# A decoder layer on eight cores: ScalarE's trip to another table, the second half's B and C pieces and the early in-projections change places

## The chip, the cores and the metric

The kernel runs as one program on the 8 cores of one Trainium2 chip. The batch has two sequences of 512 tokens. Each core takes one sequence and, at the end, 128 of its tokens: core `batch*4 + own` writes the output block `own` of its sequence. The cores do not talk to each other. The metric is the device time in microseconds (us) of the slowest core.

Each core has five engines with queues of their own: TensorE (PE) for matmuls, VectorE (DVE), ScalarE (ACT) for activation functions, GpSimd (POOL), and SyncE (SP), which issues the DMAs here. They meet only at semaphores.

## The reference, cut to what matters

```python
x = layernorm(x + L0_attn(x))      # a selective scan (Mamba mixer); this is where the change lies
x = layernorm(x + L0_xattn(x))     # cross attention to 77 context tokens, 16 heads
x = layernorm(x + L0_ffn(x))       # routed self attention, then 8 routed experts

def L0_attn(x):                    # x: 512 x 128 per sequence; D_INNER 256, D_STATE 16, DT_RANK 64
    xs, res = split(x @ W_in)                       # "in-projections", 256 columns each
    u       = silu(conv1d(xs, conv_k, 4 taps, causal) + conv_b)
    dt_raw, Bm, Cm = split(u @ W_x)                 # 64, 16 and 16 columns
    delta   = clip(softplus(dt_raw @ W_dt + b_dt), 0.001, 0.1)
    dA      = exp(delta * -exp(A_log))              # one decay for each channel, state and token
    dBu     = delta * u * Bm
    h_t     = dA_t * h_{t-1} + dBu_t ;  y_t = sum over the 16 states of h_t * C_t
    return ((y + u * D) * silu(res)) @ W_out
```

## The kernel before, in words

Channels lie on the 128 partitions (two groups of them, `HV` = 2), tokens along the free dimension. The mixer is worked in two halves of 256 tokens. In each half the 16 states are taken in 8 pairs, so there are 16 **units** `u` = 0 to 15; unit 8 is the first of the second half.

**Prologue.** SP issues the loads in one written order (lines 359 to 377). PE transposes x, projects it (`project_in(hf, branch, ...)`, L416: branch 0 is xs, branch 1 is z, the `res` of the reference), and convolves (`convolve`, L429, 16 matmuls for a half). ACT applies Silu (`conv_out`, L1361) and gives `uT`. PE projects that to dt, B and C (`project_dbc`, L439); DVE copies dt out (`take_dt`, L954) and splits B and C into three bf16 pieces each, whose sum is the float (`take_bc`, L960 to L963), so that a bf16 matmul with a selecting matrix (`sel32`) can spread one state's row over all partitions without loss. Softplus is `log(1 + exp(.))`: ACT does the exponential (`dt_exp`, L1367) and the logarithm (`dt_log`, L1372), DVE caps the argument and makes a correction term (`cap`, L968, L971), and `step_sizes` (L985 to L995) gives `delta` and `du = delta * u`.

**The scans.** For each unit DVE multiplies `du` with the spread B row (`scan_input`, L1033, "dBu" below) and runs the recurrence along the tokens (`scan`, L1059, 1024 elements in one instruction). ACT makes the unit's four decays (`decays`, L1418), takes the spread C row out of PSUM (`c_take`, L1437) and copies the last state for the second half (`carry_out`, L1430). POOL multiplies the states with C (`products`, L1641), and PE adds the products up by a matmul with the identity (`add_states`, L524). PE also spreads B three units ahead and C two units ahead (L498, L509). Each engine has a loop over the 16 units, written out by hand, and the extra work of the second half is set between units by `if u == ...`: this alone sets the order on each engine.

**The second half's preparation** stands inside the first half's scans. At `u == 2` ACT leaves the table with Exp and Ln for the one with Silu: `second_half` (L1398 to L1405) loads the Silu table, does `conv_out` for half 1 and Silu on both z, waits for PE's `project_dbc(1)`, copies dt out, and loads the Exp and Ln table again. `dt_exp(1)` follows at `u == 3`, `dt_log(1)` at `u == 5`. DVE does `cap(1)` after scan 3, `take_bc(1)` after scan 4 and `step_sizes(1)` after scan 6; POOL does two halves of the softplus correction (L1705, L1709) in between.

A scan waits for its decays, for its dBu and, through the two buffers of `states`, for the product and the carry of two units before:

```python
            dve.wait_ge(s["dbu_done"], u + 1)
            dve.wait_ge(s["decay_ready"], Q * (u + 1))
            ...
                dve.wait_ge(s["prod_done"], u - 1)
```

After the scans come the cross attention, the routers, attention over the sequence and the experts; there the chain of waits goes from engine to engine. Nothing of that part is changed.

## Time and profile before

| what | value |
|---|---|
| median of 3 runs (lowest, highest) | 173.17 us (173.07, 173.5) |
| the profiled execution | 172.72 us |
| its span on the slowest core (core 3), first to last instruction | 170.9 us |
| spans of the 8 cores | 167.6 to 170.9 us |
| mean granted TensorE clock of the 8 cores | 0.924 to 0.961 of full |
| busy share of the span on core 3: PE, DVE, ACT, POOL | 77%, 70%, 44%, 40% |
| share of the chain that ended last: DVE, PE, issue, ACT, POOL, DMA | 36%, 31%, 11%, 9%, 6%, 4% |

The profiled execution's time is 1.8 us more than its slowest span; that is what lies around the instructions. Three stretches can be told apart on core 3: the prologue up to the first dBu (24.4 us), the scans up to 93.6 us, in which DVE is hardly ever idle, and the rest, a chain through all engines. Times in rows are us from the span's start.

### The profile page before, as it was taken

To read this page: it belongs to the slowest core of one execution; us is meant where nothing else is said; L and a number is where in the kernel's file an instruction comes from. 1 tells how busy PE (TensorE), PEld (TensorE's weight loads), DVE (VectorE), ACT (ScalarE), POOL (GpSimd) and SP (SyncE) were. 2 spreads that over 40 slices of the span, in tenths; PEclk is the share of its full clock that TensorE was granted. 3 is DMA by queue.
4 is the path that set the end of the run, shared out by engine and by line. 5 is a ranking of instruction groups with operands and counts; after the bars stand their busy time and mean duration, and the time that the engine had idled before them with its cause. 6 is when DMAs were issued, how large, how long until landed. Compare 5 with 4: busy or idle time off the path is not lost.

```text
span 170.9 us, 2348 instructions; the slowest of 8 cores (167.6 to 170.9 us)
## 1 busy us (share of the span) xinstructions
PE 132.4 (77%) x807; PEld 85.7 (50%) x807; DVE 120.2 (70%) x218; ACT 74.5 (44%) x166; POOL 68.2 (40%) x67
## 2 busy tenths in 40 slices
PE   7569994579959559679677779778799699999960
PEld 6357682325323222255223267447468478876650
DVE  0258699957999989999999992993693755025373
ACT  0005889787953784553702046464502112170310
POOL 1035104996939456654767410062035700000321
PEclk9957998589978987999999999999999969999997
DMA  3899980000000000000000000000000000000000
GB/s 94 224 245 224 256 224 1 0 0 2 2 0 0 0 0 0 0 0 4 2 0 0 0 0 4 0 2 4 0 2 4 0 0 0 4 0 0 0 0 17
DMA packets 9518, 5.62 MB, mean 33 GB/s; under 512 B 840, under 2 KB 9173, under 8 KB 9506
## 3 DMA queue, kind: packets, MB, share of 16 engines
q1 hardware_dynamic: 9506, 5.47, 12.5%
q8 instruction: 6, 0.10, 0.2%
q14 instruction: 6, 0.05, 0.1%
HBM read 5.40 MB, written 0.07 MB: 32 GB/s over the span
## 4 chain that ended last, share of the span: by engine, by line
DVE 36%; PE 31%; issue 11%; ACT 9%; POOL 6%; DMA 4%; SPq 1%; DVEq 1%; POOLq 0%; ACTq 0%
DVE states L1059 13%; DVE ps L1033 7%; DMA x<-in_x 4%; PE ps L788 4%; PE ps L798 4%; PE ps L429 3%; ACT decay L1418 3%; PE ps L439 2%; PE ps L681 2%; PE ps L779 2%; POOL prod L1641 2%; POOL soft L1641 1%; DVE xs_max L1144 1%; PE ps L894 1%; PE ps L524 1%
## 5 line engine op out<-in xcount | busy, mean ns | idle before, releaser
L524 PE MATMUL ps<-prod,const 128*128 128x512 f32 x60 | 32.8, 674 | 2.9 <-POOL prod L1641 2.8
L1641 POOL TENSOR_TENSOR prod<-states,c_rep 128x1024 f32<-128x1024 f32 x10 | 23.7, 2370 | 18.1 <-DVE states L1059 16.4
L1059 DVE TENSOR_TENSOR_SCAN states<-decay,ps 128x1024 f32<-128x1024 f32 x11 | 25.1, 2286 | 4.0 <-ACT carry L1430 2.8
L1652 POOL TENSOR_TENSOR rstd<-var_eps,minus_half 128x2 f32<-128x2 f32 (+1 forms) x6 | 3.9, 654 | 52.8 <-DVE var_eps L1092 52.8
L1033 DVE TENSOR_TENSOR ps<-du,ps 128x1024 f32<-128x1024 f32 x16 | 19.6, 1228 | 1.0
L1418 ACT ACTIVATE decay<-delta,neg_a 128x255 f32<-128x255 f32 x44 | 18.6, 496 | 0.6 <-DVE delta L993 0.6
L524 PEld LDWEIGHTS ps<-prod,const 128*128 128x128 f32 x60 | 11.6, 210 | 14.6 <-issue 9.8
L498 PE MATMUL ps<-bc_parts,sel 96*128 96x256 bf16 x32 | 6.5, 287 | 12.0 <-DVE ps L1033 12.0
L1641 POOL TENSOR_TENSOR prod<-states,late 128x1024 f32<-128x1024 f32 x5 | 11.8, 2350 | 8.6 <-DVE states L1059 8.5
L498 PEld LDWEIGHTS ps<-bc_parts,sel 96*128 96x128 bf16 x32 | 2.6, 98 | 22.5 <-issue 22.0
L1059 DVE TENSOR_TENSOR_SCAN states<-late,ps 128x1024 f32<-128x1024 f32 x5 | 11.4, 2286 | 0.7 <-DVE ps L1041 0.6
L1437 ACT ACTIVATE c_rep<-ps 128x512 f32<-128x512 f32 x11 | 6.5, 592 | 9.1 <-PE ps L509 9.1
L429 PE MATMUL ps<-xsT,conv_k 128*128 128x256 f32 x32 | 9.9, 472 | 0.0
L798 PEld LDWEIGHTS ps<-w_v,prod 128*128 128x128 f32 x64 | 9.0, 209 | 0.6 <-issue 0.2
L788 PE MATMUL ps<-prod,w_k 128*128 128x256 f32 x32 | 9.3, 414 | 0.0
L798 PE MATMUL ps<-w_v,prod 128*128 128x128 f32 x64 | 9.2, 294 | 0.0
L1418 ACT ACTIVATE late<-delta,neg_a 128x255 f32<-128x255 f32 x20 | 8.5, 497 | 0.0
L429 PEld LDWEIGHTS ps<-xsT,conv_k 128*128 128x128 f32 x32 | 7.7, 249 | 1.4
L1271 DVE TENSOR_TENSOR prod<-nT,ps 128x512 f32<-128x512 f32 x8 | 5.4, 682 | 4.2 <-PE ps L779 4.2
L404 PE MATMUL ps<-pick_bf,ident_bf 128*128 128x512 bf16 x30 | 8.3, 379 | 0.0
L1484 ACT ACTIVATE xp<-xp 128x1232 f32<-128x1232 f32 x4 | 4.9, 1228 | 6.8 <-DVE xp L1155 6.8
L509 PE MATMUL ps<-bc_parts,sel 96*128 96x256 bf16 x32 | 6.7, 294 | 1.1 <-ACT late L1437 1.1
(246 smaller groups left out, 261.7 us busy)
## 6 DMA issues: line engine op xcount, KB each, us to landing
w<-in_L_ffn_w SPq DMA_DIRECT2D x2, 512.0 KB, 7.4
conv_k<-in_L_attn_conv_k SPq DMA_DIRECT2D x1, 512.0 KB, 4.9
w_k<-in_L_ffn_k_proj SPq DMA_DIRECT2D x1, 512.0 KB, 6.9
w_v<-in_L_ffn_v_proj SPq DMA_DIRECT2D x1, 512.0 KB, 8.8
w_q<-in_L_ffn_q_proj SPq DMA_DIRECT2D x1, 512.0 KB, 9.1
w_o<-in_L_ffn_o_proj SPq DMA_DIRECT2D x1, 512.0 KB, 7.7
const<-in_consts SPq DMA_DIRECT2D x1, 258.0 KB, 5.7
x<-in_x SPq DMA_DIRECT2D x2, 128.0 KB, 4.4
```

Source lines behind the costliest of these rows:

```text
L404: pe.matmul(bank(at), ident_bf[:], pick_bf[:].rearrange("p k t -> p (k t)"), start=True, stop=True)
L429: mm = pe.matmul(ps[:, conv_bank(hf, g), conv_col(hf, g):conv_col(hf, g) + TH], conv_k[:, t, P * g:P * g + P], xsT[:, g, TH * hf + t:TH * ...
L498: mm = pe.matmul(ps[:, u % 2, TH * i:TH * (i + 1)], sel32[:, 2 * m + i, :], bc_parts[:, hf, :], start=True, stop=True)
L509: mm = pe.matmul(ps[:, C_BANK, TH * i:TH * (i + 1)], sel32[:, NS + 2 * m + i, :], bc_parts[:, hf, :], start=True, stop=True)
L524: mm = pe.matmul(bank(y_bank(hf)), ident, products_of[u][:, HV * i:HV * (i + 1), :], start=(m == 0 and i == 0), stop=(m == PAIRS - 1 and i ...
L788: mk = pe.matmul(ps[:, K_BANKS[hf], 0:TH], w_k[:, e, :], xe[:, g % 4, i, :], start=(e == 0), stop=(e == E - 1), skip_group_check=True)
L798: mv_ = pe.matmul(ps[:, V_BANKS[hf], P * k:P * (k + 1)], xe[:, g % 4, i, P * k:P * k + P], w_v[:, e, :], start=(e == 0 and k == 0), stop=( ...
L1033: dve.tensor_tensor(d_bu.rearrange("p (n h) t -> p n h t", n=2), du[:, hf].unsqueeze(1).to_broadcast([P, 2, HV, TH]), halves_of(u % 2).uns ...
L1059: dve.tensor_tensor_scan(states[:, u % 2].rearrange("p q t -> p (q t)"), decay[u % 3].rearrange("p q t -> p (q t)"), d_bu.rearrange("p q t ...
L1418: act.activation(decay[u % 3][:, q, 1:], delta[:, hf, h, 1:], ACT.Exp, scale=neg_a[:, h, n:n + 1]).then_inc(s["decay_ready"], 1)
L1437: act.activation(c_rep[u % 3].rearrange("p n t -> p (n t)"), bank(C_BANK), ACT.Copy).then_inc(s["crep_ready"], 1)
L1641: pool.tensor_tensor(products_of[u].rearrange("p (n h) t -> p n h t", n=2), states[:, u % 2].rearrange("p (n h) t -> p n h t", n=2), c_rep ...
```

## The change

1. **In-projections.** PE runs z of half 0, xs of half 1 and z of half 1 right after the transposes of x's second half, ahead of the first convolution. Before, xs of half 1 stood behind the convolution, and both z behind `project_dt(0)`. x's second half is loaded ahead of `conv_k`. z has other PSUM banks.
2. **Silu of z.** ACT loads the Silu table at the start and applies Silu to z straight from PSUM there. Two copies of z and two Silu inside the scans go.
3. **Half 1's xs** is copied by DVE, not by ACT.
4. **The detour** (`second_half`) moves from `u == 2` to `u == 4`, holds only the two `conv_out`, a table load on each side and one copy of all 96 rows of dt, B and C (`dbc_sb`), which now waits behind the second table load. `dt_exp(1)` and the C take of unit 4 come a unit later, behind the decays of unit 5. `project_dbc(1)` and `project_dt(1)` stand together at `u == 2` on PE.
5. **Half 1's B and C pieces** are made by POOL from `dbc_sb` (`second_bc`) behind product 3, not by DVE from PSUM behind scan 4.
6. `cap(1)` stands between dBu 5 and scan 5 on DVE, not behind scan 3. POOL's two parts of the softplus correction both stand behind product 4.
7. The cross attention's mask pieces (six operations on one partition) go from DVE's prologue to POOL, behind the first `delta`; `context_keys` goes on POOL from behind product 1 to behind product 8.

ScalarE from unit 1 on before the change (`decay` and `late` are the three buffers of decays, `late` and `c_rep` those of C; `soft` holds the softplus parts):

```order
L1418 ACTIVATE decay<-delta,neg_a 128x255 x4
L1437 ACTIVATE c_rep<-ps 128x512
L1418 ACTIVATE late<-delta,neg_a 128x255 x4
L1430 ACTIVATE carry<-states 128x4
L1398 ACT_TABLE_LOAD
L1361 ACTIVATE uT<-ps,small 128x256 x2
L1356 ACTIVATE zT<-zT 128x512 x2
L1404 ACTIVATE dt_raw<-ps 64x256
L1405 ACT_TABLE_LOAD
L1418 ACTIVATE decay<-delta,neg_a 128x255 x4
L1437 ACTIVATE late<-ps 128x512
L1437 ACTIVATE c_rep<-ps 128x512
```

ScalarE from unit 3 on in the changed kernel:

```order
L1403 ACTIVATE decay<-delta,neg_a 128x255 x4
L1422 ACTIVATE c_rep<-ps 128x512
L1415 ACTIVATE carry<-states 128x4
L1403 ACTIVATE decay<-delta,neg_a 128x255 x4
L1415 ACTIVATE carry<-states 128x4
L1385 ACT_TABLE_LOAD
L1349 ACTIVATE uT<-ps,small 128x256 x2
L1388 ACT_TABLE_LOAD
L1390 ACTIVATE dbc_sb<-ps 96x256
L1403 ACTIVATE late<-delta,neg_a 128x255 x4
L1415 ACTIVATE carry<-states 128x4
L1355 ACTIVATE soft<-ps,small 128x256 x2
```

Before, the detour lies between the decays of units 2 and 3; now it lies between those of units 4 and 5, without the two Silu on `zT`, and the exponential (`soft`) follows behind the decays of unit 5.

PE's start before (`xsT` is the convolution's input):

```order
L416 MATMUL ps<-xT,w_in 128x256 x2
L409 MATMUL ps<-const,x 128x128 x2
L429 MATMUL ps<-xsT,conv_k 128x256 x8
L416 MATMUL ps<-xT,w_in 128x256 x2
L439 MATMUL ps<-uT,w_x 96x256 x2
L470 MATMUL ps<-sim_sq,ones 128x16
L448 MATMUL ps<-dt_raw,w_dt 128x256 x2
L416 MATMUL ps<-xT,w_in 128x256 x2
```

PE's start in the changed kernel:

```order
L419 MATMUL ps<-xT,w_in 128x256 x2
L412 MATMUL ps<-const,x 128x128 x2
L419 MATMUL ps<-xT,w_in 128x256 x6
L432 MATMUL ps<-xsT,conv_k 128x256 x8
L442 MATMUL ps<-uT,w_x 96x256 x2
L476 MATMUL ps<-sim_sq,ones 128x16
L454 MATMUL ps<-dt_raw,w_dt 128x256 x2
```

All four in-projections now stand ahead of the convolution, and `project_dbc` (L439, now L442) follows it directly. (A float matmul of these rows is two in the trace.)

GpSimd from product 3 to product 5 in the changed kernel; before, one operation on `soft` stood behind product 3 and one behind product 5, and nothing on `bc_parts`:

```order
L1642 TENSOR_TENSOR prod<-states,c_rep 128x1024
L1691 CAST bc_parts<-dbc_sb 32x256
L1693 TENSOR_TENSOR bc_rest<-dbc_sb,bc_parts 32x256
L1695 CAST bc_parts<-bc_rest 32x256
L1697 TENSOR_TENSOR bc_parts<-bc_rest,bc_parts 32x256
L1642 TENSOR_TENSOR prod<-states,c_rep 128x1024
L1726 TENSOR_TENSOR soft<-soft 128x512
L1730 TENSOR_TENSOR soft<-soft 128x512
L1642 TENSOR_TENSOR prod<-states,late 128x1024
```

Four operations on 32 partitions have come in front of product 4, and both on `soft` stand in front of product 5.

The diff, cut to its core:

```diff
@@ SP @@
             sp.dma_start(w_in[:], a["L0_attn_W_in"]).then_inc(ld["win"], 16)
+            sp.dma_start(x[:, 1], halves_in(1)).then_inc(ld["x1"], 16)
             sp.dma_start(conv_k[:], a["L0_attn_conv_k"].rearrange("k i o -> i k o")).then_inc(ld["conv"], 16)
             sp.dma_start(small[:], a["small"]).then_inc(ld["conv"], 16)
-            sp.dma_start(x[:, 1], halves_in(1)).then_inc(ld["x1"], 16)
@@ PE @@
             project_in(0, 0, xs_bank(0), "xs_psum0")
             x_transposes_in(1)
+            project_in(0, 1, z_bank(0), "z_psum")
+            project_in(1, 0, xs_bank(1), "xs_psum0")
+            project_in(1, 1, z_bank(1), "z_psum")
             pe.wait_ge(ld["conv"], 32)
             pe.wait_ge(s["fills_ready"], 5)
             convolve(0)
-            project_in(1, 0, xs_bank(1), "xs_psum0")
...
-                if u == 0:
+                if u == 2:
                     project_dbc(1)
-                if u == 1:
                     project_dt(1)
@@ DVE @@
             x_take(1)
+            conv_input(1)
...
-            link(dve.tensor_copy(mask_f[:], mask_i[:]))
...
                 scan_input(u)
+                if u == 5:
+                    cap(1)
                 scan(u)
-                if u == 3:
-                    cap(1)
-                if u == 4:
-                    take_bc(1)
                 if u == 6:
                     step_sizes(1)
@@ ACT @@
+            act.preload_act_table_set("silu_and_others")
+            gate_branch(0)
+            gate_branch(1)
             act.wait_ge(ld["conv"], 32)
             conv_out(0, 0)
             conv_out(0, 1)
...
-            act.wait_ge(s["xs_psum0"], HALVES)
-            act.activation(xsT[:, :, TAPS - 1 + TH:TAPS - 1 + 2 * TH], halves_of(xs_bank(1)), ACT.Copy).then_inc(s["xs_ready"], 1)
             dt_exp(0)
-            z_take(0)
             dt_log(0)
-            z_take(1)
...
                 conv_out(1, 1)
-                gate_branch(0)
-                gate_branch(1)
+                act.preload_act_table_set("natural_log_exp_and_others")
                 act.wait_ge(s["dbc_psum"], HALVES)
-                act.activation(dt_raw[:, 1, :], ps[0:DTR, dbc_bank(1), 0:TH], ACT.Copy).then_inc(s["dtraw_ready"], 1)
-                act.preload_act_table_set("natural_log_exp_and_others")
+                act.activation(dbc_sb[:], ps[0:96, dbc_bank(1), 0:TH], ACT.Copy).then_inc(s["dtraw_ready"], 1)
...
-                if u == 3:
-                    c_take(2)
-                if u != 2:
+                if u == 5:
+                    act.wait_ge(s["scan_done"], 4)
+                    carry_out(3)
+                    dt_exp(1)
+                    c_take(4)
+                if u != 4:
                     c_take(u)
...
-                if u == 2:
+                if u == 4:
                     second_half()
-                if u == 3:
-                    dt_exp(1)
@@ POOL @@
+            def second_bc():
+
+                rows = dbc_sb[DTR:96, :]
+                pool.wait_ge(s["prod_done"], 4)
+                pool.wait_ge(s["dtraw_ready"], HALVES)
+                pool.tensor_copy(bc_parts[64:96, 1, :], rows).then_inc(s["parts_done"], 1)
...
+            pool.wait_ge(s["delta_ready"], 1)
+            mask_pieces()
...
-                if u == 1:
+                if u == PAIRS:
                     context_keys()
...
                 if u == 3:
+                    second_bc()
+                if u == 4:
...
                     pool.tensor_tensor(r_dt[:, 1], e_dt[:, 1], r_dt[:, 1], ALU.subtract).then_inc(s["w_ready"], 1)
-                if u == 5:
+                if u == 4:
```

## Rows read from the trace of the kernel before

**Rows 1.** Span and mean granted clock of each core.
```profile
core 2: 169.9 us, clock 0.951
core 3: 170.9 us, clock 0.924
```
**Rows 2.** Chain that ended last, core 3: start us, us, what.
```profile
3.20 6.64 DMA x<-in_x
...
10.58 5.87 PE ps L429 x16
16.45 0.86 PE ps L416 x4
17.31 0.88 PE ps L439 x4
...
32.11 2.04 PE ps L439 x4
```
**Rows 3.** DVE in order of time, core 3: start, us, form, [idle before].
```profile
24.35 1.23 DVE L1033 TENSOR_TENSOR ps<-du,ps 128x1024 f32<-128x1024 f32 x1
...
28.00 1.23 DVE L1033 TENSOR_TENSOR ps<-du,ps 128x1024 f32<-128x1024 f32 x1
...
39.35 2.29 DVE L1059 TENSOR_TENSOR_SCAN states<-decay,ps 128x1024 f32<-128x1024 f32 x1 [2.81 <-ACT carry L1430]
...
45.91 0.42 DVE L960 CAST bc_parts<-ps 32x256 bf16<-32x256 f32 x1
...
47.74 1.23 DVE L1033 TENSOR_TENSOR ps<-du,ps 128x1024 f32<-128x1024 f32 x1
...
60.08 1.23 DVE L1033 TENSOR_TENSOR ps<-du,ps 128x1024 f32<-128x1024 f32 x1
```
**Rows 4.** Core 3's stretches: length, busy PE PEld DVE ACT POOL, PEclk, DMA, GB/s.
```profile
8.00:9.00 1.00, 0.00 (x0) 0.00 (x0) 0.00 (x0) 0.00 (x0) 0.00 (x0) 0.76 0.95 274
...
11.00:12.00 1.00, 1.00 (x4) 0.81 (x3) 1.00 (x3) 0.00 (x0) 1.00 (x2) 0.50 0.94 252
```
**Rows 5.** PE in order of time, core 5.
```profile
6.07 1.10 PE L416 MATMUL ps<-xT,w_in 128*128 128x256 f32 x4 [0.16 <-DVE xT L944]
...
9.73 3.62 PE L429 MATMUL ps<-xsT,conv_k 128*128 128x256 f32 x16
```
**Rows 6.** PE in order of time, core 2.
```profile
6.55 2.08 PE L416 MATMUL ps<-xT,w_in 128*128 128x256 f32 x4 [0.55 <-DMA w_in<-in_L_attn_W_in]
9.85 0.69 PE L409 MATMUL ps<-const,x 128*128 128x128 f32 x2 [1.22 <-DMA x<-in_x]
10.33 5.05 PE L429 MATMUL ps<-xsT,conv_k 128*128 128x256 f32 x16
```
**Rows 7.** DVE in order of time, core 2.
```profile
23.27 1.23 DVE L1033 TENSOR_TENSOR ps<-du,ps 128x1024 f32<-128x1024 f32 x1
```
**Rows 8.** ACT in order of time, core 3.
```profile
29.92 1.28 ACT L1398 ACT_TABLE_LOAD   x1
31.22 0.84 ACT L1361 ACTIVATE uT<-ps,small 128x256 f32<-128x256 f32 x2
...
40.02 0.84 ACT L1367 ACTIVATE soft<-ps,small 128x256 f32<-128x256 f32 x2 [0.80 <-PE ps L448]
40.75 1.69 ACT L1418 ACTIVATE decay<-delta,neg_a 128x255 f32<-128x255 f32 x4
```
**Rows 9.** PE in order of time, core 3.
```profile
39.91 1.98 PE L524 MATMUL ps<-prod,const 128*128 128x512 f32 x4
```
**Rows 10.** POOL in order of time, core 3.
```profile
30.29 2.94 POOL L1629 TENSOR_TENSOR sim_rn<-sim_ss,minus_half 128x16 f32<-128x16 f32 x1
...
38.17 2.35 POOL L1641 TENSOR_TENSOR prod<-states,late 128x1024 f32<-128x1024 f32 x1
42.07 2.56 POOL L1641 TENSOR_TENSOR prod<-states,c_rep 128x1024 f32<-128x1024 f32 x1 [1.54 <-PE ps L524]
44.60 1.27 POOL L1705 TENSOR_TENSOR soft<-soft 128x512 f32<-128x512 f32 x1
```

More of the change, by code:

```diff
@@ L168, in decoder_layer @@
         uT = sb("uT", [P, HALVES, HV, TH])
-        dt_raw = sb("dt_raw", [DTR, HALVES, TH])
+        dt_raw = sb("dt_raw", [DTR, TH])
+        dbc_sb = sb("dbc_sb", [96, TH])
+        bc_rest = sb("bc_rest", [64, TH])
+        dt_rows = [dt_raw[:], dbc_sb[0:DTR, :]]
         bc_parts = sb("bc_parts", [96, HALVES, TH], BF16)
@@ L285, in z_bank @@
         def z_bank(hf):
-            return (1, 3)[hf]
+            return (3, 5)[hf]
         def conv_bank(hf, g):
@@ L435, in project_dbc @@
                 if hf:
-                    pe.wait_ge(s["z_ready"], HALVES)
+                    pe.wait_ge(s["e_ready"], HV)
                 for h in range(HV):
@@ L446, in project_dt @@
                     pe.wait_ge(s["u_ready"], HV * HALVES)
+                else:
+                    pe.wait_ge(s["z_ready"], HALVES)
                 for h in range(HV):
-                    mm = pe.matmul(ps[:, dt_bank(hf, h), TH * hf * h:TH * hf * h + TH], w_dt[:, P * h:P * h + P], dt_raw[:, hf, :],
+                    mm = pe.matmul(ps[:, dt_bank(hf, h), TH * hf * h:TH * hf * h + TH], w_dt[:, P * h:P * h + P], dt_rows[hf],
                                    start=True, stop=True)
@@ L982, in step_sizes @@
                     dve.wait_ge(s["logsum_ready"], 1)
-                    dve.wait_ge(s["bc_ready"], HALVES)
+                    dve.wait_ge(s["dtraw_ready"], HALVES)
                     step = bank(DELTA).rearrange("p (h t) -> p h t", h=HV)
@@ L1065, in gated @@
                 dve.wait_ge(s["sum_done"], PAIRS * (hf + 1))
-                dve.wait_ge(s["silu_ready"], hf + 1)
+                dve.wait_ge(s["z_ready"], hf + 1)
                 if hf:
@@ L1347, in _, with gate_branch @@
         def _(act):
-            def z_take(hf):
+            def gate_branch(hf):
                 act.wait_ge(s["z_psum"], hf + 1)
-                act.activation(zT[:, hf].rearrange("p h t -> p (h t)"), bank(z_bank(hf)), ACT.Copy).then_inc(s["z_ready"], 1)
-            def gate_branch(hf):
-                act.wait_ge(s["z_ready"], hf + 1)
-                z = zT[:, hf].rearrange("p h t -> p (h t)")
-                act.activation(z, z, ACT.Silu).then_inc(s["silu_ready"], 1)
+                act.activation(zT[:, hf].rearrange("p h t -> p (h t)"), bank(z_bank(hf)), ACT.Silu).then_inc(s["z_ready"], 1)
             def conv_out(hf, g):
@@ L1469, in _ @@
                     context_take()
-                if 0 <= u - 2 < PAIRS:
+                if 2 <= u < PAIRS + 2 and u != 5:
                     act.wait_ge(s["scan_done"], u - 1)
                     carry_out(u - 2)
-                if u == 2:
+                if u == 4:
                     second_half()
-                if u == 3:
-                    dt_exp(1)
                 if u == 5:
@@ L1606, in _, with link, mask_pieces @@
             pool.wait_ge(s["fills_ready"], 5)
+            def link(ins, n):
+                ins.then_inc(s["pool_chain"], 1)
+                pool.wait_ge(s["pool_chain"], n)
             pool.memset(decay[2][:, :, 0:1], 0.0).then_inc(s["third_ready"], 1)
+            def mask_pieces():
+                link(pool.tensor_copy(mask_f[:], mask_i[:]), 1)
+                link(pool.tensor_scalar(mask_f[:], mask_f[:], -1.0, NEG, ALU.add, ALU.mult), 2)
+                link(pool.tensor_copy(mask_small[0:1], mask_f[:]), 3)
+                link(pool.tensor_tensor(mask_rest[32:33], mask_f[:], mask_small[0:1], ALU.subtract), 4)
+                link(pool.tensor_copy(mask_small[32:33], mask_rest[32:33]), 5)
+                pool.tensor_tensor(mask_small[64:65], mask_rest[32:33], mask_small[32:33],
+                                   ALU.subtract).then_inc(s["masksmall_ready"], 1)
             def context_keys():
@@ L1683, in x2_own_block @@
                     pool.wait_ge(s["x2own_ready"], 2 * k + 1)
+            def second_bc():
[3 more added lines that the diff above has]
+                pool.tensor_copy(bc_parts[64:96, 1, :], rows).then_inc(s["parts_done"], 1)
+                pool.wait_ge(s["parts_done"], 1)
+                pool.tensor_tensor(bc_rest[32:64, :], rows, bc_parts[64:96, 1, :], ALU.subtract).then_inc(s["parts_done"], 1)
+                pool.wait_ge(s["parts_done"], 2)
+                pool.tensor_copy(bc_parts[32:64, 1, :], bc_rest[32:64, :]).then_inc(s["parts_done"], 1)
+                pool.wait_ge(s["parts_done"], 3)
+                pool.tensor_tensor(bc_parts[0:32, 1, :], bc_rest[32:64, :], bc_parts[32:64, 1, :],
+                                   ALU.subtract).then_inc(s["bc_ready"], 1)
+                pool.wait_ge(s["bc_ready"], HALVES)
             def carry_in(half):
@@ L1690, in carry_in @@
                 pool.tensor_tensor(carried[:, ms], carry[:, ms], first_decay[:, ms], ALU.mult).then_inc(s["carried_ready"], 1)
+            pool.wait_ge(s["delta_ready"], 1)
+            mask_pieces()
+            pool.wait_ge(s["masksmall_ready"], 1)
             for u in range(UNITS):
```

18 lines of the change are left out of this document (4 added, 14 removed).

## The prediction

> **What bounds the kernel now.** I read the spans of the cores first, then the chain of waits of core 3, the slowest, then DVE, ACT, PE and POOL in order of time, and last the prologue of the other cores. The spans lie within 170.9 us, and the cores differ little [rows 1]; the time is that of whichever core is last. Core 3's prologue is a chain: x's second half, issued at 3.20, lands at 9.84; PE transposes it, then runs the first half's convolution for 5.87 us, an in-projection that this convolution's result does not need for 0.86, and `project_dbc` for 0.88, which ends at 18.19 [rows 2]. From there DVE works alone up to the first dBu at 24.35 [rows 3], 6.16 later.
>
> From the first dBu on DVE sets the pace. The reader is to see two dBu starts 3.65 us apart [rows 3], a dBu and a scan with hardly a gap. Two things break that rhythm: scan 3 starts only at 39.35, after 2.81 us of idleness that ended on an ACT row, and behind scan 4 `take_bc` holds DVE from 45.91 to the next dBu at 47.74, 1.83 us [rows 3]. The first comes from ScalarE's detour: table load at 29.92, two Silu, then a wait for `project_dbc(1)`, which took 2.04 us on PE where the same work took 0.88 at 17.31 [rows 2, 8]; only then the second table load and the decays. So the eight units of the first half, first dBu to ninth at 60.08, take 35.73 us [rows 3].
>
> **The scans, part by part.** The detour moves two units back and loses two Silu on z. Decays run ahead of the scans, so the question is whether the next ones are late again. I count from the first dBu (t = 0), a unit being 3.65. Product 0 can end at 1.26 + 2.29 + 2.35 = about 6.0 [rows 3, 10]; `add_states(0)`, 1.98 at full clock [rows 9], ends at 8.0; dBu 2 ends at 2 x 3.65 + 1.23 = 8.5, and PE spreads B and C behind it, up to about 9.4. ACT takes that C row (estimate 0.6), makes the decays of unit 4 in 1.69 and is at 11.7; a table load of 1.28, two Silu in 0.84 and the second load of 1.28 [rows 8] end at 15.1. `project_dbc(1)` must be done by then: PE stands behind product 1, which waits for `router_roots` with its 2.94 [rows 10] and ends near 11.5, so PE is at it by 14.4 and ends at 15.3. Copy 0.4, decays of unit 5, carry and `dt_exp(1)` in 0.84 [rows 8]: ACT is done at 18.4. DVE wants the exponential for `cap(1)` behind dBu 5, at 5 x 3.65 + 1.23 = 19.5. Slack 1.1 us, and the stall of 2.81 goes. If PE runs at half clock there, as it did in the detour of before (2.04 for 0.88 [rows 2]), `add_states(0)` costs up to 2 us and `project_dbc(1)` 1.16 more, and `cap(1)` is late by up to 2.1. On the slowest of eight cores I take 0.3 for it: PE has less idle time here than before, since it no longer waits for ACT ahead of `add_states(0)`.
>
> `take_bc(1)` leaves DVE: 1.83 saved. Its four steps go to POOL behind product 3. The nearest row is 1.27 for a two-input operation of 512 elements [rows 10]; at half the length I take 0.64 for each, casts too, in all 2.5 and with the semaphores 2.7. The bounds are 0.6 (if partitions count, 32 of 128) and 11.8 (four at 2.94, the longest small operation [rows 10]). Product 3 ends near 17.0, so the pieces are done at 19.7, product 4 at 22.1, and the two softplus parts (1.27 each [rows 10]) at 24.7; DVE wants them behind scan 6, at 6 x 3.65 + 3.55 + 0.6 for `cap(1)` = 26.1. Slack 1.4: covered, up to pieces of 4.1. `cap(1)` costs DVE the same wherever it stands. `context_keys` behind product 8 makes POOL late once by half a us, and a scan only needs the product of two units before: nothing.
>
> GpSimd and VectorE get in each other's way at one place: product 3 took 2.56 us, with `cap(1)` on DVE beside it, against 2.35 for the product before it [rows 10]. The Trainium skill says that GpSimd shares its SBUF interfaces with VectorE and that they contend when VectorE is in a two-port mode or reads two SBUF inputs (page "GPSIMD Engine Reference", section "Key points"). By that rule the mask pieces, released by the first `delta` just as DVE computes `du` from two SBUF inputs, and the B and C pieces could cost DVE something too. By the row it was POOL that paid, 0.2 us, and I take nothing; the other end is one DVE operation held through one small POOL operation, 0.7.
>
> So the scans give 2.81 + 1.83 - 0.3 = 4.3 us, between 2.5 and 4.7.
>
> **The prologue, part by part.** Three in-projections go in front of the convolution, 0.86 each at full clock [rows 2], 2.6 together. x's second half is a quarter of `conv_k` and now stands ahead of it in the queue, so I take it as landed when the first in-projection ends; `conv_k` and `small` land no later than 9.84, when the last of the same bytes landed before [rows 2]. PE then is at the convolution at about 10.0 on core 3 instead of 10.58. The larger part is the clock. PE is idle before x lands, the granted clock falls at 8.76 and is 0.50, that is 1.2 GHz, through most of the convolution [rows 4]; on core 5 the same convolution took 3.62 instead of 5.87 [rows 2, 5]. The three projections fill that hole, so the convolution should take 3.62 and end at 13.6 instead of 16.45. The projection behind it goes too, and Silu (0.5) is then the only thing in front of `project_dbc`: 0.3 more. Core 3's first dBu: 24.35 - 2.85 - 0.3 = 21.2. DVE's own prologue could be late instead, but the mask pieces have left it, and its cast of `sel32` ends before `project_dbc`. On ACT the xs copy goes too, 0.6.
>
> But not every core starts at full clock. On core 2 the first in-projection took 2.08 us where four such matmuls take 0.86 [rows 2, 6], and the convolution, although PE had been busy since 9.85 but for moments, 5.05: PE was at 1.2 GHz from the start and rose only within the convolution. Cores 4 and 6 show the same pattern; the other five have that of core 5, whose first in-projection took 1.10 [rows 5]. There the three projections, which stood at full clock behind the convolution, move into the slow stretch. First in-projection until 8.63, transposes 0.69, three projections between 2.6 and 6.2: the convolution starts between 11.9 and 15.5 instead of 10.33, and then takes 3.62 instead of 5.05 [rows 6]. PE is busy without the gap of 1.22 us that it had [rows 6], so I take the rise early among the projections: start at 12.2, end at 15.8, Silu and `project_dbc` 1.4, DVE's 6.16: first dBu at 23.4, against 23.27 before [rows 7]. These cores gain nothing, or lose up to 1.5.
>
> The Trainium skill says that the clock's rise and fall is not tied to the start of a kernel, so that one kernel shows different numbers of slow matmuls from run to run (page "TensorE: Matmul & The Clock Gate", section "What's actually happening"). The trace agrees as far as it goes: the same first in-projection took 1.10 us on core 5 and 2.08 on core 2 [rows 5, 6]. By it some core of eight should have a slow start in nearly every run.
>
> From the first dBu to the end core 2 needs 169.9 - 23.27 = 146.6 and core 3 170.9 - 24.35 = 146.6 [rows 1, 3, 7], so the last first dBu decides: 23.4 instead of 24.35, 0.95 saved on the slowest core, though core 3 alone would save 3.2.
>
> **The sum.** 172.72 - 4.3 - 0.95 = 167.5 us against the profiled execution. The median of the runs is 0.45 above that execution; the last digits of both terms are weaker than that, and I predict 167.5.
>
> **The rivals.**
> 1. *All cores gain the whole prologue.* If the projections keep PE busy enough to lift the clock on every core before the convolution, the last first dBu is near 21.7: 172.72 - 4.5 - 2.7 = 165.5. For it: core 5's 3.62. Against it: three of eight cores were slow up to the middle of the convolution.
> 2. *The projections don't run under the weights' landing on the slow cores, or the exponential becomes the new wait.* With 1.2 GHz through all three projections the first dBu of such a core moves to about 24.8, 0.45 later than the last one now; the time is 172.72 - 4.3 + 0.45 = 168.9. A PE at half clock in the detour leaves `cap(1)` late by 2.1 instead of 0.3: 169.3. For both: half clock is seen at either place. Against both: PE has less idle time at both than before.
> 3. *GpSimd becomes the bound, slower.* If each of the four pieces costs what `sim_rn` cost [rows 10], 2.94, the pieces take 11.8 instead of 2.7, the softplus parts end at 33.8 instead of 24.7, and DVE stands behind scan 6 for 7.7 us: 167.5 + 7.7 = 175.2. It starts to cost once the pieces take over 4.1 us and loses the whole gain at about 9.3. Against it: POOL's multiplications are in proportion to their length (1.27 for 512 elements, 2.35 for 1024 [rows 10]), and only the power in `sim_rn` is not.
>
> **How the numbers follow.** The forecast, 166.4 to 168.4, has 0.52; rival 1 (165 to 166.4) 0.16; rival 2 (168.4 to 171) 0.25; rival 3 0.03; something that takes all the gain without being seen here 0.04. The range 165.2 to 169.6 leaves out the tails of rivals 1 and 2 and the last two, in all about 0.17. What this measurement can tell from no change is 0.3%, 0.5 us. Faster by more than that: 0.94, all of the first three but a rest; the same 0.02; slower 0.04.
>
> **What would show it.** Right: scan 3 without idle time before it, no B or C row on DVE behind scan 4, eight units in about 31.3 us; the convolution in 3.6 us on cores whose first in-projection took 1.1. Wrong: idle time on DVE in front of `cap(1)` that ends on ACT, or behind scan 6 that ends on POOL; a first dBu later than 24 us on any core; x's second half landing after 7.5 us; a convolution of 5 us or more on core 3's kind of core.

## The result, and the profile after

| | before | after |
|---|---|---|
| median of the runs | 173.12 us (172.6 to 173.5) | 167.94 us (167.57 to 170.42) |
| ratio of the times | | 0.970, 95% interval 0.967 to 0.973 |
| profiled execution, its slowest span | 172.72, 170.9 | 168.21, 166.4 |
| first dBu, latest core | 24.35 | 23.70 |
| first dBu to ninth | 35.73 | 33.2 |
| ninth dBu to sixteenth | 29.65 | 29.65 |
| sixteenth dBu to the end, slowest core | 81.17 | 80.05 |

The forecast was 167.5 us within 165.2 to 169.6. On two of the four chips that the experiments ran on, pairs of cores fell to a granted clock of about 0.80 from some 14 us on, in 32 of 33 executions of variants (173.2 to 176.2 us) and in 2 of 22 of the kernel before, while the changed kernel itself was not run there, so that runs 1, 2, 10 and the first of 9 have no time and run 8 has a single one, and only their cores at 0.92 or more are read (and the prologue, which lies ahead of 14 us).

The slowest core is now core 7: its scans are like the others', its last part is longer. The columns of all rows below are start, duration, engine, line, operation, tiles and shapes, count, and in brackets idle time in front and what ended it. First VectorE of the changed kernel, core 7, in order of time:

```profile
23.51 1.23 DVE L1028 TENSOR_TENSOR ps<-du,ps 128x1024 f32<-128x1024 f32 x1
...
34.48 1.23 DVE L1028 TENSOR_TENSOR ps<-du,ps 128x1024 f32<-128x1024 f32 x1
35.74 2.29 DVE L1054 TENSOR_TENSOR_SCAN states<-decay,ps 128x1024 f32<-128x1024 f32 x1
38.13 1.23 DVE L1028 TENSOR_TENSOR ps<-du,ps 128x1024 f32<-128x1024 f32 x1
39.39 2.29 DVE L1054 TENSOR_TENSOR_SCAN states<-decay,ps 128x1024 f32<-128x1024 f32 x1
41.78 1.23 DVE L1028 TENSOR_TENSOR ps<-du,ps 128x1024 f32<-128x1024 f32 x1
42.92 0.42 DVE L969 TENSOR_SCALAR soft<-soft 128x512 f32<-128x512 f32 x1
43.38 2.47 DVE L972 TENSOR_SCALAR soft<-soft 128x512 f32<-128x512 f32 x1
45.77 2.27 DVE L1054 TENSOR_TENSOR_SCAN states<-late,ps 128x1024 f32<-128x1024 f32 x1
...
51.61 0.67 DVE L986 TENSOR_SCALAR ps<-soft 128x512 f32<-128x512 f32 x1
...
56.70 1.23 DVE L1028 TENSOR_TENSOR ps<-du,ps 128x1024 f32<-128x1024 f32 x1
```

Against [rows 3]: scan 3 (35.74) follows its dBu with no idle time, where 2.81 us stood, and behind scan 4 the next dBu comes at once, where the B and C pieces took 1.83. But `cap(1)`'s second operation, L972, takes 2.47 us (2.46 to 2.57 on the eight cores); its twin in the first half takes 0.43. No idle time is shown, since the engine counts as busy. So the eight units take 33.19 us. Of the 4.64 us that went, 2.04 came back in one row.

GpSimd of the same core beside it:

```profile
40.53 0.39 POOL L1691 CAST bc_parts<-dbc_sb 32x256 bf16<-32x256 f32 x1
...
42.19 0.66 POOL L1697 TENSOR_TENSOR bc_parts<-bc_rest,bc_parts 32x256 bf16<-32x256 f32 x1
43.15 2.41 POOL L1642 TENSOR_TENSOR prod<-states,c_rep 128x1024 f32<-128x1024 f32 x1 [0.30 <-PE ps L532]
45.93 1.27 POOL L1726 TENSOR_TENSOR soft<-soft 128x512 f32<-128x512 f32 x1 [0.37 <-DVE soft L972]
47.34 1.26 POOL L1730 TENSOR_TENSOR soft<-soft 128x512 f32<-128x512 f32 x1
```

The four pieces are done in 2.3 us, product 4 starts at 43.15, 0.2 ahead of L972, and ends at 45.56; L972 ends at 45.85. The softplus parts end at 48.60, well ahead of the step sizes at 51.61. ScalarE was in time (core 7): its exponential ends at 42.30, 0.6 ahead of the cap:

```profile
41.48 0.82 ACT L1355 ACTIVATE soft<-ps,small 128x256 f32<-128x256 f32 x2
```

TensorE's prologue, a core whose matmuls start at half speed (7) and one whose don't (3):

```profile
6.62 2.08 PE L419 MATMUL ps<-xT,w_in 128*128 128x256 f32 x4 [0.55 <-DMA w_in<-in_L_attn_W_in]
...
8.91 3.25 PE L419 MATMUL ps<-xT,w_in 128*128 128x256 f32 x12
12.00 3.62 PE L432 MATMUL ps<-xsT,conv_k 128*128 128x256 f32 x16
```

```profile
6.34 1.13 PE L419 MATMUL ps<-xT,w_in 128*128 128x256 f32 x4 [0.90 <-DMA w_in<-in_L_attn_W_in]
...
7.69 2.90 PE L419 MATMUL ps<-xT,w_in 128*128 128x256 f32 x12
10.42 3.62 PE L432 MATMUL ps<-xsT,conv_k 128*128 128x256 f32 x16
```

The convolution takes 3.62 to 3.65 us on all eight cores (3.62 to 6.08 before; [rows 2, 5, 6] are three of them). The granted clock of the windows reads 1.00 on both cores up to 20 us, so the half speed at core 7's start is read from the durations alone (2.08 us for 1.13). The first dBu comes at 21.3 and 21.9 on the two cores of the second kind, at 22.4 to 23.7 on the other six.

The last part was not in the prediction. TensorE around the second half's routing weights, core 3, before and after:

```profile
135.84 0.28 PE L737 MATMUL ps<-ident_bf,rw_parts 128*24 128x128 bf16 x2 [1.24 <-DVE rw_parts L1236]
136.59 0.61 PE L779 MATMUL ps<-rwT,sel 24*128 24x256 bf16 x4 [0.47 <-ACT rwT L1523]
...
137.90 1.58 PE L788 MATMUL ps<-prod,w_k 128*128 128x256 f32 x4
139.28 1.91 PE L798 MATMUL ps<-w_v,prod 128*128 128x128 f32 x8
```

```profile
130.81 0.28 PE L738 MATMUL ps<-ident_bf,rw_parts 128*24 128x128 bf16 x2 [1.08 <-DVE rw_parts L1229]
131.56 0.61 PE L780 MATMUL ps<-rwT,sel 24*128 24x256 bf16 x4 [0.47 <-ACT rwT L1509]
...
132.87 1.03 PE L789 MATMUL ps<-prod,w_k 128*128 128x256 f32 x4
133.73 1.05 PE L799 MATMUL ps<-w_v,prod 128*128 128x128 f32 x8
```

The same matmuls take 1.58 and 1.91 us before, 1.03 and 1.05 after: half clock (1.2 GHz) behind two idle times of TensorE, and full clock behind the same two. The windows of the same stretch say it by the granted clock (columns: window and length, busy time of PE, PEld, DVE, ACT and POOL with counts, clock, DMA share, GB/s), before and after:

```profile
134.00:137.00 3.00, 1.29 (x12) 0.81 (x10) 1.62 (x9) 0.84 (x3) 2.06 (x4) 1.00 0.00 0
137.00:140.00 3.00, 3.00 (x16) 2.27 (x15) 2.54 (x6) 0.34 (x2) 0.00 (x0) 0.70 0.00 0
```

```profile
133.00:136.00 3.00, 3.00 (x25) 2.60 (x24) 1.52 (x5) 0.64 (x2) 0.00 (x0) 1.00 0.00 0
```

Before, seven of eight cores have this stretch, and need 81.0 to 81.3 us from the sixteenth dBu to the end; core 5 has none and needs 79.4. After, no core has it, and seven need 79.4 to 79.6; core 7 has another, at 109 to 112 us, and needs 80.05.

The two slowest cores, 3 before and 7 after, so differ by 0.84 (first dBu) + 2.54 (eight units) + 1.12 (last part) = 4.50 us, the whole difference of the spans.

### The profile page after: what moved, and what is told of

It reads as the page before. It is cut to its first block, busy times and chain, and to the rows that moved or that the text cites. A ratio compares the mean times of both kernels' runs of the same rounds, so it can differ in the third digit from the quotient of the medians.

```text
span 166.4 us, 2347 instructions; the slowest of 8 cores (163.6 to 166.4 us)
## 1 busy us (share of the span) xinstructions
PE 133.9 (80%) x807; PEld 86.7 (52%) x807; DVE 118.8 (71%) x209; ACT 72.8 (44%) x163; POOL 73.3 (44%) x77
## 4 chain that ended last, share of the span: by engine, by line
DVE 36%; PE 36%; issue 9%; ACT 8%; POOL 5%; DMA 3%; SPq 1%; DVEq 1%; POOLq 0%
DVE states L1054 14%; DVE ps L1028 8%; PE ps L532 4%; PE ps L789 4%; PE ps L799 3%; PE ps L419 3%; DMA w_in<-in_L_attn_W_in 3%; PE ps L654 2%; PE ps L432 2%; PE ps L682 2%; ACT decay L1403 2%; PE ps L780 2%; POOL prod L1642 1%; POOL soft L1642 1%; PE ps L895 1%
## 5 line engine op out<-in xcount | busy, mean ns | idle before, releaser
L532 PE MATMUL ps<-prod,const 128*128 128x512 f32 x60 | 35.0, 714 | 5.0 <-POOL prod L1642 5.0
L1054 DVE TENSOR_TENSOR_SCAN states<-decay,ps 128x1024 f32<-128x1024 f32 x11 | 25.1, 2286 | 1.2 <-DVE ps L1036 1.0
L432 PE MATMUL ps<-xsT,conv_k 128*128 128x256 f32 x32 | 8.8, 431 | 0.0
L789 PE MATMUL ps<-prod,w_k 128*128 128x256 f32 x32 | 8.7, 394 | 0.0
L799 PE MATMUL ps<-w_v,prod 128*128 128x128 f32 x64 | 8.4, 276 | 0.0
L799 PEld LDWEIGHTS ps<-w_v,prod 128*128 128x128 f32 x64 | 8.1, 192 | 0.5 <-issue 0.2
L432 PEld LDWEIGHTS ps<-xsT,conv_k 128*128 128x128 f32 x32 | 6.9, 223 | 1.1
```

The lines of the kernel that those rows point to most:

```text
L432: mm = pe.matmul(ps[:, conv_bank(hf, g), conv_col(hf, g):conv_col(hf, g) + TH], conv_k[:, t, P * g:P * g + P], xsT[:, g, TH * hf + t:TH * ...
L532: mm = pe.matmul(bank(y_bank(hf)), ident, products_of[u][:, HV * i:HV * (i + 1), :], start=(m == 0 and i == 0), stop=(m == PAIRS - 1 and i ...
L789: mk = pe.matmul(ps[:, K_BANKS[hf], 0:TH], w_k[:, e, :], xe[:, g % 4, i, :], start=(e == 0), stop=(e == E - 1), skip_group_check=True)
L799: mv_ = pe.matmul(ps[:, V_BANKS[hf], P * k:P * (k + 1)], xe[:, g % 4, i, P * k:P * k + P], w_v[:, e, :], start=(e == 0 and k == 0), stop=( ...
L1054: dve.tensor_tensor_scan(states[:, u % 2].rearrange("p q t -> p (q t)"), decay[u % 3].rearrange("p q t -> p (q t)"), d_bu.rearrange("p q t ...
```

## The experiments

All variants start from the changed kernel. `-` is what it has, `+` what the variant has.

**1. GpSimd waits for the cap.** What holds L972?

```
 for u in range(UNITS):
+    if u == 4:
+        pool.wait_ge(s["back_ready"], 1)     # signalled by L972
     products(u)
```

> GpSimd waits for VectorE's cap of the second half (L972, its second operation) before it begins product 4. Theory (a GpSimd product in flight holds VectorE's two-port operations out of the memory they share): L972 takes 0.43 us in place of 2.47, scan 5 and all that follows on VectorE comes 2.05 us earlier, product 4 begins some 0.6 us later (43.8 in place of 43.15), the softplus sum ends about 49.2, under scan 6 (about 49.5), so no wait comes in its place: eight units 31.2 us in place of 33.2, time about 165.9 us. Rival A (L972 is long for its own inputs or for ScalarE's exponential): it stays at about 2.5 us, the time at 167.9. Rival B (the sum on GpSimd becomes late by its 0.6 us and VectorE waits there): L972 0.43, but up to 0.6 us of idle in front of the step sizes, time 166.5.

Core 7, VectorE and GpSimd:

```profile
42.96 0.43 DVE L972 TENSOR_SCALAR soft<-soft 128x512 f32<-128x512 f32 x1
43.66 2.29 DVE L1054 TENSOR_TENSOR_SCAN states<-late,ps 128x1024 f32<-128x1024 f32 x1 [0.27 <-issue]
```

```profile
43.52 2.35 POOL L1642 TENSOR_TENSOR prod<-states,c_rep 128x1024 f32<-128x1024 f32 x1 [1.08 <-DVE soft L972]
```

L972 takes 0.43 on all eight cores, and the eight units 31.5 to 31.6 us on the six at full clock. No wait takes its place. So product 4 is what held it. The expected 165.9 us stays untested. The spans of these six are 162.2 to 165.7, against 163.6 to 166.4, so that little of the gain is left at the slow end: on four of them the last part takes 80.6 to 81.3 us (two stretches of half clock at 132 to 137 us, two at 110 to 114), on the other two 79.4 and 79.6. On these four the 1.7 us won in the scans went there.

**2. Another form of the same operation.**

```
-ins = dve.tensor_scalar(r_dt[:, 1], e_dt[:, 1], 1.0, -1.0, add, add)
+ins = dve.scalar_tensor_tensor(r_dt[:, 1], e_dt[:, 1], 1.0, <ones, spread>, add, subtract)
```

> The same second operation of the cap at the same place, beside the same product 4, but written with two tensor inputs (the exponential and a column of ones spread over the row) in place of one tensor and two constants. Theory (the hold belongs to the operation's form, one f32 input read over both ports): it runs beside the product in about 0.6 to 0.7 us, the time of a VectorE operation of two f32 inputs of 512 columns, with product 4 still in flight; scan 5 comes 1.8 us earlier, time about 166.2 us. Rival A (anything on VectorE that starts under product 4 waits for its end, or the operation's inputs are late): 2.4 to 2.5 us again, time 167.9. Rival B (the product is slowed in return): product 4 goes from 2.4 to over 3 us.

Core 7, VectorE and GpSimd:

```profile
43.23 2.73 DVE L973 SCALAR_TENSOR_TENSOR soft<-soft,ones 128x512 f32<-128x512 f32 x1
```

```profile
42.78 2.62 POOL L1645 TENSOR_TENSOR prod<-states,c_rep 128x1024 f32<-128x1024 f32 x1
```

The expectation fell: with two SBUF inputs it is held too, to 0.56 us behind the product's end, 2.73 to 2.84 us on the four cores where it starts under product 4, and 0.69 on the others. Rival A stood so far, but dBu and scans do run beside products; what they have is an operand in PSUM.

**3. The result into PSUM**, nothing else of place or order. GpSimd's subtraction, which read that result, reads the exponential twice instead, so the kernel leaves out the small softplus correction of the second half; operations and sizes stay.

```
-ins = dve.tensor_scalar(r_dt[:, 1], e_dt[:, 1], 1.0, -1.0, add, add)
+ins = dve.tensor_scalar(<PSUM bank 3>, e_dt[:, 1], 1.0, -1.0, add, add)
```

> The second operation of the second half's cap writes its result into a free PSUM bank in place of SBUF; place and order are the changed kernel's. GpSimd's subtraction then reads the exponential twice, so that the small correction of the second half's softplus is left out (it adds zeros), with the same operations and sizes. Theory (what is held under a running GpSimd product is an operation of VectorE whose operands all lie in SBUF; one with an operand in PSUM, as dBu and the scans, runs beside it): the operation takes 0.65 to 0.70 us with product 4 in flight, scan 5 comes 1.8 us earlier, dBu 0 to dBu 8 takes 31.7 us. Rival (every operation of this kind waits, wherever its result goes): it ends 0.3 us or more behind the end of product 4 again, 2.4 to 2.8 us, dBu 0 to dBu 8 33.2 to 33.5.

Core 3, GpSimd, then VectorE:

```profile
43.29 2.35 POOL L1645 TENSOR_TENSOR prod<-states,c_rep 128x1024 f32<-128x1024 f32 x1 [0.44 <-PE ps L532]
```

```profile
43.36 0.69 DVE L975 TENSOR_SCALAR ps<-soft 128x512 f32<-128x512 f32 x1
44.07 2.29 DVE L1057 TENSOR_TENSOR_SCAN states<-late,ps 128x1024 f32<-128x1024 f32 x1
```

As the theory had it: 0.69 us in the middle of a product of 2.35, neither held, and 31.5 us for the eight units on all eight cores. The time did not fall: 168.23 us, one execution. All eight cores now have a half-clock stretch in the last part, five at 131 to 137 us (81.1 to 81.3 from the sixteenth dBu) and three at 110 to 116 (80.4 to 80.6). Core 5, TensorE, the place shown above:

```profile
129.62 0.28 PE L738 MATMUL ps<-ident_bf,rw_parts 128*24 128x128 bf16 x2 [1.25 <-DVE rw_parts L1232]
...
131.67 1.46 PE L789 MATMUL ps<-prod,w_k 128*128 128x256 f32 x4
132.92 1.91 PE L799 MATMUL ps<-w_v,prod 128*128 128x128 f32 x8
```

**4. The changed kernel again**, on a second chip, beside 5 to 7.

> The changed kernel once more, beside the variants. Theory (the stretch of half clock that the kernel before has at 133 to 141 us on seven of its eight cores hangs on when the rest of the program is entered, and the changed kernel's entry avoids it): last first-half-type dBu (dBu 15) to the end takes 79.4 to 80.1 us on the undisturbed cores, L972 takes 2.46 to 2.57, dBu 0 to dBu 8 takes 33.2; time 167.6 to 168.2 us. Rival (the missing stretch in the one profile was luck): some cores have 81.0 to 81.3 from dBu 15 to the end and the slowest core is 1.2 us longer, time up to 169.4.

167.72 us (167.59 to 168.03), ratio 0.970 (0.966 to 0.974). The last part takes 79.4 to 79.65 on all eight cores, L972 2.47 to 2.57, the eight units 33.2 to 33.3. So the missing stretch was no luck of one profile: none of 16 cores of the changed kernel has it at that place, and seven of eight of the kernel before do. The rest of the program is the same; what differs is when it is entered. The sixteenth dBu starts at 88.2 to 89.7 us before, 84.2 to 86.5 after, 83.0 to 85.1 in the third run. But the time of entry alone doesn't decide it: between 84.1 and 85.2 us four cores of the third run have the stretch at that place and six of the changed kernel don't. What brings the fall on one core and not on another, the runs don't show.

**5. The pieces back on VectorE**, behind scan 4 (`take_bc(1)` there, `second_bc()` gone).

> The second half's B/C pieces are made on VectorE behind scan 4 again (four operations, 1.83 us in the kernel before), not on GpSimd; everything else as in the changed kernel. Theory (the cap's second operation waits for the end of product 4, whose start is set by TensorE and ScalarE, not by GpSimd's own work): product 4 starts where it did, VectorE reaches the cap 1.8 us later and so stalls only 0.3 to 0.5 us in place of 2.05; dBu 0 to dBu 8 takes 33.3 to 33.6 us in place of 33.2, so that moving the pieces was worth next to nothing in this order. Rival (the two costs add, as the sum of the prediction has it): 35.0 us.

Core 3, VectorE and GpSimd:

```profile
42.69 1.67 DVE L969 TENSOR_SCALAR soft<-soft 128x512 f32<-128x512 f32 x1
```

```profile
41.72 2.35 POOL L1644 TENSOR_TENSOR prod<-states,c_rep 128x1024 f32<-128x1024 f32 x1 [3.38 <-PE ps L532]
```

The eight units take 33.0 to 34.3 us, 33.7 in the middle: 0.5 more than with the pieces on GpSimd, not 1.8. VectorE reaches the cap later under the same product, so on seven cores the first operation is held, 0.86 to 1.67 us, and the second not. Here L969 ends at 44.36, 0.29 behind the product's end at 44.07, as L972 did in the changed kernel (45.85 against 45.56): the held operation runs when the product is done. The pieces' 1.83 and the hold don't add. (One time, 170.74; its slowest core has a first dBu of 24.58 and a last part of 81.7.)

**6. The detour back in unit 2**, with `cap(1)` behind scan 3 and TensorE's projections in units 0 and 1.

> ScalarE's detour stands in unit 2 again, the exponential at the end of unit 3, the cap behind scan 3 and TensorE's projections of the second half in units 0 and 1, as in the kernel before; the pieces stay on GpSimd, the gate's activations in the prologue, and the second table load ahead of the wait for the projection. Theory (of the 2.81 us stall the load hidden under that wait takes 1.3, and the cap behind scan 3 meets no product for long): idle in front of scan 3 of 0.7 us (projection at full clock) to 1.5 us (half clock), cap operations of 0.40 and 0.43 us, dBu 0 to dBu 8 of 32.2 to 33.1 us, that is no longer than the changed kernel's 33.2. Rival (the place of the detour is what the stall hangs on): idle of 2.5 to 2.8 us in front of scan 3, 34.0 to 34.3 us.

167.98 us. The eight units take 33.15 to 33.67, and the idle time in front of scan 3 is 2.12 on the core with the least and 2.65 on the one with the most (0 and 3): between the theory and the rival. Core 3, ScalarE and VectorE:

```profile
33.25 0.38 ACT L1391 ACTIVATE dbc_sb<-ps 96x256 f32<-96x256 f32 x1 [0.81 <-PE ps L442]
...
37.44 0.60 ACT L1423 ACTIVATE c_rep<-ps 128x512 f32<-128x512 f32 x1 [1.74 <-PE ps L517]
```

```profile
38.27 2.29 DVE L1055 TENSOR_TENSOR_SCAN states<-decay,ps 128x1024 f32<-128x1024 f32 x1 [2.65 <-ACT carry L1416]
```

With two Silu and the exposed load gone, ScalarE is ready for unit 3 earlier, and then waits 1.74 us for the C row from TensorE, which stands behind `project_dbc(1)` (2.02) and `add_states` (3.62) at half clock. The stall was as much TensorE's as ScalarE's. So of the 2.5 us that the eight units lost, this kernel has 2.1 to 2.6 without the detour's move; the move then takes away a stall of 2.1 to 2.65 and puts the 2.0 to 2.1 of the held L972 in its place.

**7. Filling TensorE's idle time in the last part**, on top of 1.

```
 keys_values(3)
+<4 matmuls of 512 columns that nobody reads>
 weights_t(1)
+<2 more>
```

> GpSimd's wait for the cap in front of product 4 (as in the run of that wait alone) and, in the rest of the program, four filling matmuls of 512 columns ahead of the second half's weight transposes and two behind them, whose result nobody reads, so that TensorE no longer idles 1.08 and 0.47 us there. Theory (these two idle times are what lets the clock fall on some cores a little later): no core has a half-clock stretch at 130 to 141 us, dBu 15 to the end takes 79.4 to 79.7 us on every undisturbed core in place of 81.0 to 81.3 on some; with dBu 0 to dBu 8 at 31.5 and a slowest first dBu of 23.7 the slowest span is 164.4, time 166.2 us. Rival A (the fall has another cause): some cores still show 81 us there, time 167.5. Rival B (the fills delay the transposes): the tail is 0.2 to 0.5 us longer on all cores.

Core 5, TensorE:

```profile
127.94 1.03 PE L828 MATMUL ps<-pick_bf,ident_bf 128*128 128x512 bf16 x4
129.18 0.28 PE L738 MATMUL ps<-ident_bf,rw_parts 128*24 128x128 bf16 x2 [0.21 <-DVE rw_parts L1233]
...
131.23 1.03 PE L789 MATMUL ps<-prod,w_k 128*128 128x256 f32 x4
```

No core has the stretch at 130 to 141 us, and seven of eight need 79.4 to 79.85 from the sixteenth dBu; one has a stretch at 111 to 116 (80.64). The mean span over 48 cores of six executions is 164.0 us, against 165.1 over 32 of the changed kernel on the same chip. But the time, 167.79 us (ratio 0.971, 0.967 to 0.976), is that of run 4: it is set by one core of eight. In the profile that is core 1, where the input weights land late, the projections run at half speed (first dBu 24.73) and TensorE is at half clock at 42 to 47 us, so that GpSimd's product and the scan behind it are late:

```profile
42.92 3.60 PE L532 MATMUL ps<-prod,const 128*128 128x512 f32 x4
```

```profile
50.41 2.29 DVE L1058 TENSOR_TENSOR_SCAN states<-decay,ps 128x1024 f32<-128x1024 f32 x1 [1.42 <-ACT carry L1419]
```

**8. The in-projections behind the convolution again**, with the gate's activations and the second half's convolution input.

> The three later in-projections stand behind the convolution of the first half again, the gate's two activations and the second convolution input behind it too; all else as in the changed kernel. Theory (TensorE idle for the landing of the convolution weights lets its clock fall, and the projections in that hole keep it up): the convolution takes 4.5 to 6.1 us on most cores as in the kernel before, in place of 3.6 on all, and with the projections behind it the first dBu comes at 24.3 to 25.5 us on the slowest core in place of 23.7: time 168.6 to 169.6. Rival (the clock at the convolution has nothing to do with what stands in front of it): the convolution stays at 3.6 us; the projections' 3.3 us go partly beside other work, first dBu 23.5 to 24, time within 0.4 of 167.9.

One time, 170.75 us. The convolution takes 3.72 us on core 6 and 5.29 to 6.62 on the other seven. TensorE of core 0, then of core 2, the slowest:

```profile
9.39 5.41 PE L432 MATMUL ps<-xsT,conv_k 128*128 128x256 f32 x16 [2.10 <-DMA small<-in_small]
```

```profile
10.42 6.62 PE L432 MATMUL ps<-xsT,conv_k 128*128 128x256 f32 x16 [1.42 <-DMA small<-in_small]
16.87 2.75 PE L419 MATMUL ps<-xT,w_in 128*128 128x256 f32 x12
```

So the projections in front are what keeps the convolution at 3.62. The theory's mechanism, idle for the landing and then half clock, is seen on cores 0, 3 and 7: idle for 1.72 to 2.10 us, and the granted clock falls to 0.50 at 10.7, 9.3 and 8.9 us. The other four slow ones (1, 2, 4, 5), whose first in-projection took 1.71 to 2.08, were at half speed before the idle time. The theory's price was too small, first dBu 26.65 on the slowest core for the 25.5 that were the upper end, since all three projections (2.75) now stand between convolution and `project_dbc`, where the kernel before had one.

**9. A longer warm-up** (30 and 13 matmuls for 26 and 8), alone twice and with 7 once.

> Thirty warm-up matmuls in place of 26 ahead of the first transposes and 13 in place of 8 behind them, so that TensorE's idle 0.58 and 0.55 us there are nearly filled. Theory (cores whose first in-projection takes 2.02 to 2.08 us start it at half clock because the engine was interrupted before): on those cores (six of eight) it takes 1.13 us, first dBu 23.1 to 23.7 becomes 21.9 to 22.5, time 166.7. Rival A (the clock's rise does not hang on those gaps): still six or so cores with 2.05 us, time 167.9 within 0.3. Rival B (the warm-ups outlast the landing of x): transposes begin up to 0.3 us later everywhere, time 168.2.

> The changed kernel with the longer warm-up alone, once more. Theory: on undisturbed cores the first in-projection takes 1.13 us on seven or eight of eight (two to four of eight in the two profiles of the changed kernel), the first dBu comes at 21.3 to 22.7 us, dBu 0 to dBu 8 still takes 33.2 with the cap held: spans 164.1 to 165.6, time 166.4 to 167.4. Rival A (the gain is on cores that are not the slowest): 167.7 as without it. Rival B (disturbed as in its first run): 174.

> GpSimd's wait for the cap, the six filling matmuls around the second weight transposes, and the longer warm-up (30 and 13) together. Theory: first in-projection 1.13 us on seven or all of the undisturbed cores, first dBu 21.5 to 22.8 there, dBu 0 to dBu 8 31.5, dBu 15 to the end 79.4 to 79.7; spans 162.2 to 163.6, and where one core still starts at half clock (first dBu 23.7) 164.4: time 165.4 to 166.2 us. Rival A (the core whose weights land last sets the time, whatever the clock): a first dBu of 24 to 25 stays on one core, with a wait behind the cap of 1.5 us on it as the run without the warm-up had: time 167.8. Rival B (with TensorE busier at the start, the pairs of cores fall to a clock of 0.8 from 14 us on, as in the first run of the warm-up): 171 to 175 us.

The first in-projection takes up to 1.3 us on 7, 5 and 5 of eight cores (6 of 16 without, and 33 of 80 over all ten profiles of the shorter one), which speaks for a part of the idle time in front. The time gains nothing: alone 168.52 us (ratio 0.973, 0.970 to 0.976), with 7 168.39 (0.969, 0.964 to 0.974). Alone it is rival A, the slowest core being one whose first in-projection still takes 2.08 (first dBu 24.13). With 7 it is neither theory nor rival: in the profile seven cores need 162.6 to 164.8, and core 7, with half clock at 112 to 119 us, 166.5. One of its six executions came to 166.25 us. The second run of the warm-up alone also shows the hold with GpSimd left alone: on four cores L972 comes ahead of product 4 and takes 0.43, on the four where the product starts first 2.46 to 2.51.

**10. More filling, at 108 us** (four matmuls for one ahead of the first router transposes), with 1 and 7.

> GpSimd's wait for the cap and the six filling matmuls around the second weight transposes, as before, and four filling matmuls in place of one ahead of the first half's router transposes, where TensorE idled 0.90 us in front of a half-clock stretch at 111 to 119 us that one core in eight showed. Theory (idle time of TensorE is what lets the clock fall in the rest of the program): dBu 15 to the end 79.4 to 79.7 us on every undisturbed core; the slowest core is then the one whose weights land last, first dBu 23.7 to 24.7, dBu 0 to dBu 8 31.5 (33.0 where TensorE is at half clock around the cap): slowest span 164.4 to 166.9, time 166.2 to 168.6, median near 167. Rival (the stretches only move to other places, or to other cores): one or two cores in eight still have 80.4 to 82 us there and the median stays at 167.7 to 168.4.

On the six cores read the last part takes 79.4 to 79.6 us, the eight units 31.5, and the spans are 162.0 to 164.4. Whether this kernel beats the changed one is open.

## Why the prediction was right or wrong

- **Scans: the term that failed.** The sum has 4.3 us, of which 0.3 off for a late ScalarE; 2.54 was measured, at the low end of its bounds (2.5) and for a reason that they did not hold. Both savings came: 2.54 and the hold's 2.04 make 4.58 of 4.64. (With the hold gone in run 1 the eight units take 31.50, 4.23 less than before, with 0.27 of idle time in front of scan 5.) The step that failed is "`cap(1)` costs DVE the same wherever it stands", and with it "I take nothing" for GpSimd and VectorE, with an upper end of 0.7. It looked at small GpSimd operations and at who paid before (product 3, 0.2 us [rows 10]), and not at the large product that now starts just ahead of `cap(1)`. The price is the rest of that product: 2.0 to 2.1 us on all 16 cores of the changed kernel's two profiles. The sign of being right, eight units in about 31.3 us, was missed with 33.2, and no sign of being wrong could show it, as a held row counts as busy. The Trainium skill's page "SBUF — State Buffer", section "Who interferes with whom", says that issue order decides who of the two blocks, and that it then blocks for the whole instruction of the other; it counts `tensor_scalar` in a two-port mode and operations with two SBUF inputs. The traces agree at each point: held at 2.47 and 2.73, released 0.29 us behind the product, 0.69 with the result in PSUM, 0.43 where the cap comes first.
- **ScalarE late at the cap, 0.3:** 0. The count gave a slack of 1.1, and 0.6 was there. The case of a TensorE at half clock (up to 2.1) exists: on one core each of runs 2, 7 and 9 VectorE waits 1.69 to 1.71 us there.
- **GpSimd's pieces:** 2.3 us for 2.7, and the softplus parts done 25.1 us behind the first dBu for 24.7. Rival 3 was never near.
- **Prologue, 0.95:** 0.65 by the latest core, 0.84 by the core that sets the time. The convolution in 3.62, the start at 12.0 for 12.2 (core 7), x's second half in time and 23.4 for the cores with a slow start (22.4 to 23.7 measured) came out; core 3's kind came to 21.3 and 21.9 for 21.2. That three of eight start slowly didn't hold: six did, then four. Rivals 1 and 2 wanted a latest first dBu of 21.7 and 24.8; it came at 23.70. The fall of core 3's granted clock at 8.76 us is a misreading of a window's mean, 0.76: the windows 8.0:8.5 and 8.5:9.0 read 1.00 and 0.51, so it fell at 8.5.
- **The last part: missed.** It was taken as equal (146.6 us on two cores). 1.1 us went there on the slowest core, 1.6 on most. The code of that part is unchanged; why the fall stays away on nearly every core is open (run 4).
- **The sum** missed by -1.76 (scans), -0.11 (prologue) and +1.12 (last part), 0.75 together. That 167.5 lies 0.44 from the median is owed to two misses of opposite sign.

## What to carry to other kernels

Before moving an operation of VectorE, list what GpSimd runs at its new place: with all operands in SBUF it can wait for the end of a GpSimd operation that started first, and the row shows it as busy, not idle. Here one operand in PSUM, or GpSimd made to wait for the short VectorE operation, took that away. And on eight cores, where the time is the slowest core's, a gain in the middle counts only if the clock stretches behind it stay away: read the last part core by core before crediting a term.

## What the hardware showed that was not expected

- A VectorE operation of 0.43 us stretched to 2.47 without a row that names the cause; its start and the product's are 0.2 us apart.
- The same tail takes 79.4 or 81.2 us according to whether TensorE's granted clock falls to 0.5 behind idle times of 1.1 to 1.25 and 0.47 us. With the hold gone some 90 us earlier, 12 of the 14 cores read in runs 1 and 3 had a half-clock stretch in the last part, seven of them at that place, against one of 16 of the changed kernel; six filling matmuls kept it away at that place on all 22 cores read in runs 7, 9 and 10.
